# Attention on one core: three buffers for the two parts of the probabilities, and the rotation's weights in blocks of 128 columns

## The chip, the cores and the metric

The kernel runs on one core of a Trainium2 chip. What counts is the device time of one execution in microseconds (us); the times shown are those of single executions, and their median is taken.

## What is computed

The inputs are x (8 batches of 512 tokens with 576 channels) and one conditioning vector of 576 numbers per batch. The work is one transformer block with adaptive layernorm, and after it a rotation in a subspace of 64 dimensions:

```python
ada = silu(c) @ W_ada + b_ada                  # six vectors of 576 per batch
h = modulate(layernorm(x), shift_msa, scale_msa)
q, k, v = split(h @ W_qkv + b_qkv)             # 16 heads of 36
attn = softmax(q @ k.T * 36 ** -0.5)
x = x + gate_msa * ((attn @ v) @ W_proj + b_proj)
h = modulate(layernorm(x), shift_mlp, scale_mlp)
x = x + gate_mlp * (gelu(h @ W_fc1 + b_fc1) @ W_fc2 + b_fc2)
U, _ = qr(P)                                   # 576 x 64
r = silu(cond) @ W.T + b                       # 2016 numbers per batch
R = expm(skew(r))                              # 64 x 64 per batch
out = x + (x @ U @ R - x @ U) @ U.T
```

All of it is in 32-bit floats. Products that need the full precision are made of two parts: a number is split in a rounded part (hi, type fp32r) and the rest (lo), and the parts are multiplied one by one.

## The kernel before

There are three stages: the set-up, the attention of all batches, and the MLP with the rotation. The change lies in the attention.

**The attention** is a pipeline written out by hand. A batch has 64 slots (SLOTS): slot n is key tile n % 4 of head n // 4. Each engine has a function slot(b, n) that issues its part of the slot, in a fixed order, and the engines wait for each other by counting semaphores. Batches -1, 0, 7 and 8 are unrolled, 1 to 6 run in hardware loops. What the engines do for slot n:

- PE (line 1065): at n % 4 == 3 it transposes the row maxima of a later head (transpose_max), at n % 4 == 1 the output of the head before (transpose_o). Then it makes the scores of slot n + 10 for the maximum (scores_for_max, line 1021) and the scores of slot n + 2 (scores, line 1037; it waits for pf of slot n, which reads the same PSUM bank). Then come the units of the slot, and last values (lines 1048 and 1049): phi and plo of slot n times the values, into the bank O.
- ACT (line 766): phi = exp(scores), rounded (line 735), then pf = exp(scores) in full (line 738). At n % 4 == 0 it copies O of the finished head to ots (take_o, line 745, after values of slot n - 1), at n % 4 == 3 it copies the transposed maxima to mrow (copy_mrow, line 753). Then it makes the rounded parts of the unit that ended in slot n - 1.
- DVE (line 882): the row maximum of slot n + 9 (line 862), plo = pf - phi (line 869), at n % 4 == 2 the division's inputs (read_o), then the rest parts of the unit of slot n - 1 (gated, line 845, for a unit p), the statistics of the next x in slots 36 to 39 (line 244) and its normalisation in slots 40 and 41.
- POOL (line 671): the division, the addition of the projected rows to x and their store (add_x, lines 667 and 669), the load of the next x in slot 32 (line 237), in slot 39 the inverse roots of the next x's variances (lines 253 and 255), and in slots 4h + 3 one elimination step of the QR factorisation (cholesky_step and sign_step), which PE's broadcast_row (line 997) of the following head waits for.
- SP (line 527): it moves the parts of q and k from qkhi and qklo to the heads' tiles qs and ks by DMA (line 546), and it loads the rotation's weights (line 521).

**phi, pf and plo have two buffers each**, by n % 2. phi and plo of slot n are written when values of slot n - 2 is done, pf of slot n when plo of slot n - 2 is done.

**Units** are the batch's other matmuls: "qk" (9 tiles of the projections to q and k), "v" (8 halves), "tr" and "p" (transposition of the attention's output and its projection, for the batch before), "ln" (transposition of the next normalised x), "el" (the elimination's broadcast) and "rv". FIRST_SLOT (line 82) says in which slot each starts; most go over two slots. All share the two PSUM banks G[0] and G[1] in turn: a unit starts only when the unit two places before it has been read by DVE (g_free).

**The unit "rv"** makes r = silu(cond) @ W.T + b for all 8 batches, a block of columns at a time. The padded W has 4096 columns. A unit takes 256 of them (rotation_rows, line 1000): two groups of 5 matmuls with weights of 128 x 128 from wrot, and 8 columns of silu(cond) streamed. There are two such units in a batch, in slots 10 and 33. DVE copies the result to vT (take_rotation, line 852), which the last stage reads. wrot has one buffer: SP waits in slot n + 2 until the matmuls of the unit of slot n are done, and then loads the next block (512 KB and 65 KB):

```python
def load_wrot(b, i):
    cols = bass.ds((2 * b + i) * (2 * PAR), 2 * PAR)
    sp.dma_start(wrot[:, 0:KT, :], w_rot[0:KT * PAR, cols]...)
    sp.dma_start(wrot[0:REM + 1, KT, :], w_rot[KT * PAR:C + 1, cols])
```

SP works in order. Its moves for a head h wait until the scores of head h - 4 are done, since there are four tiles for q and for k, so a load of wrot stands behind such waits, and later moves stand behind the load.

Of the kernel before, what the change touches and what calls it, by code (L numbers as in the profile page):

```python
# [12 lines left out]
KT = 4  # L13
# [54 lines left out]
def last_tile(h):  # L68
# [33 lines left out]
def shift(unit):  # L102

    if unit[0] in ("tr", "p"):
        return -1
    if unit[0] in ("el", "rv"):
        return 0
    early = {"ln": True, "v": unit[1] == 0, "qk": unit[1] < EARLY_QK}[unit[0]]
    return 1 if early else 0


def is_there(b, n):

    return not isinstance(b, int) or 0 <= b * SLOTS + n < BATCH * SLOTS
# [38 lines left out]
def build(nc, x, cond_t, w_ada, b_ada, w_qk, b_qk, w_v, b_v, w_proj, b_proj, w_fc1, b_fc1, w_fc2,  # L153
# [18 lines left out]
    with every:  # L172
# [246 lines left out]
        mrow = [sb(acts, f"mrow{i}", [TT, PAR], fp32r) for i in range(2)]  # L419
        pf = [sb(acts, f"pf{i}", [PAR, TOKENS]) for i in range(2)]  # L420
        phi = [sb(acts, f"phi{i}", [PAR, TOKENS], fp32r) for i in range(2)]
        plo = [sb(acts, f"plo{i}", [PAR, TOKENS], fp32r) for i in range(2)]
        ots = [sb(acts, f"ots{i}", [2 * HD + 1, TOKENS]) for i in range(2)]
# [11 lines left out]
        scaled = sb(acts, "scaled", [RANK, 2 * RANK])  # L435
        wrot = sb(acts, "wrot", [PAR, KT + 1, 2 * PAR])
# [75 lines left out]
        with nc.Block() as block:  # L512
            @block.sync
            def _(sp):
# [4 lines left out]
                def load_wrot(b, i):  # L519

                    cols = bass.ds((2 * b + i) * (2 * PAR), 2 * PAR)
                    sp.dma_start(wrot[:, 0:KT, :], w_rot[0:KT * PAR, cols].rearrange("(k p) n -> p k n", p=PAR)).then_inc(wrot_in, 16)
                    sp.dma_start(wrot[0:REM + 1, KT, :], w_rot[KT * PAR:C + 1, cols]).then_inc(wrot_in, 16)
# [3 lines left out]
                def slot(b, n):  # L527
                    for _, i in [u for u in units(b, ENDS_AT.get(n - 2, [])) if u[0] == "rv"]:
                        if not isinstance(b, int) or 2 * b + i + 1 < 2 * BATCH:
                            sp.wait_ge(g_full, g_use(b, ("rv", i)) + 1)  # L530
                            alone(sp)
                            load_wrot(b + (i + 1) // 2, (i + 1) % 2)
# [159 lines left out]
            def _(act):  # L692
# [37 lines left out]
                def probabilities(b, n):  # L730

                    act.wait_ge(s_full, b * SLOTS + n + 1)
                    if is_there(b, n - 2):
                        act.wait_ge(pv, b * SLOTS + n - 1)
                    act.activation(phi[n % 2][:, :], S[n % 2][:, :], ACT.Exp, scale=SCALE).then_inc(exp_hi, 1)  # L735
# [55 lines left out]
            def _(dve):  # L791
# [60 lines left out]
                def take_rotation(it, i):  # L852
                    u = ("rv", i)
                    dve.wait_ge(g_full, g_use(it, u) + 1)
                    dve.tensor_copy(vT[:, bass.ds((2 * it + i) * 2, 2), :],
                                    G[g_bank(it, u)][:, 0:2 * BATCH].rearrange("p (k b) -> p k b", b=BATCH)).then_inc(g_free, 1)
# [7 lines left out]
                def p_los(b, n):  # L864
                    dve.wait_ge(exp_f, b * SLOTS + n + 1)
                    dve.wait_ge(exp_hi, b * SLOTS + n + 1)
                    if is_there(b, n - 2):
                        dve.wait_ge(pv, b * SLOTS + n - 1)
                    dve.tensor_tensor(plo[n % 2][:, :], pf[n % 2][:, :], f32(phi[n % 2][:, :]), ALU.subtract).then_inc(p_lo, 1)  # L869
# [46 lines left out]
            def _(pe):  # L916
# [83 lines left out]
                def rotation_rows(it, i):  # L1000
                    u = ("rv", i)
                    pe.wait_ge(g_free, g_use(it, u) + 1)
                    pe.wait_ge(wrot_in, (2 * it + i) * 32 + 32)
                    alone(pe)
                    for k in range(2):
                        for t in range(KT + 1):
                            mm = pe.matmul(G[g_bank(it, u)][:, k * BATCH:(k + 1) * BATCH], wrot[:, t, k * PAR:(k + 1) * PAR], siluT[:, t, :],
                                           start=(t == 0), stop=(t == KT))
# [31 lines left out]
                def values(b, n):  # L1040
# [7 lines left out]
                    pe.matmul(O[0:2 * HD + 1, :], v, phi[n % 2][:, :], start=(kt == 0), stop=False)  # L1048
                    pe.matmul(O[0:2 * HD + 1, :], v, plo[n % 2][:, :], start=False, stop=(kt == TT - 1)).then_inc(pv, 1)  # L1049
# [736 lines left out]
```

## Time and profile before

| | |
|---|---|
| median of 3 executions | 2692.27 us (2688.56 to 2693.1) |
| profiled execution, its own time | 2695.13 us |
| its span, first to last instruction | 2693.5 us |
| attention, batch 0 to batch 7 | to 1481 us |
| PE busy over the span | 2381.8 us (88%) |
| DVE, ACT, POOL busy | 1433.2, 1097.7, 772.7 us |
| mean granted TensorE clock | 0.939 |
| q1 queue (SP and ACT): packets, MB | 77056, 110.35 |

The profile comes from one execution. Busy time counts what an engine executes; "<-" names what ended the idle time before an instruction. The granted clock is 1.00 where PE runs at 2.4 GHz and 0.50 where it runs at 1.2 GHz.

### The profile page before, as it was taken

Reading aid. Unit: us, or ns where it says so; the run is one execution under the profiler, and the core shown is the slowest. Engines: PE = TensorE matmul, PEld = TensorE weight load, DVE = VectorE, ACT = ScalarE, POOL = GpSimd, SP = SyncE. Lnnn points to the kernel's source line nnn. Section 1 sums busy time; section 2 is a strip of 40 time slices with the busy share of each in tenths; the row PEclk is TensorE's granted clock in tenths of the full one; section 3 lists DMA queues with packets and bytes.
Section 4 is the critical chain, followed back from the end, with each engine's and each line's share of the span. In section 5 each row is a group of like instructions: output and inputs, shape, how many; then the busy total and the mean of one; then the engine's idle time right before and its main releaser. Section 6 shows DMA issues by size and latency. Waiting matters only on the chain. (4 is left out here: it accounts for less than half of the span.)

```text
span 2693.5 us, 48930 instructions
## 1 busy us (share of the span) xinstructions
PE 2381.8 (88%) x15081; PEld 2048.1 (76%) x15081; DVE 1433.2 (53%) x2978; ACT 1097.7 (41%) x2362; POOL 772.7 (29%) x1547
## 2 busy tenths in 40 slices
PE   5698988988989789798998467999999999999998
PEld 1465766756767567576675457999999999999998
DVE  3577676676776766767766473333333333333332
ACT  1265555555555555555655122222222222222221
POOL 1043343343444344334445481111111111111110
PEclk9799989989989899898998688999999999999998
DMA  7122122231222222212221141010101010110100
GB/s 224 43 75 78 54 80 66 63 96 43 86 72 58 76 67 68 89 54 74 75 66 55 62 122 50 27 43 27 39 27 39 27 38 28 38 36 30 36 25 27
DMA packets 90196, 160.52 MB, mean 60 GB/s; under 512 B 22832, under 2 KB 34176, under 8 KB 89920
## 3 DMA queue, kind: packets, MB, share of 16 engines
q1 hardware_dynamic: 77056, 110.35, 14.2%
q0 software_dynamic: 11856, 46.60, 5.3%
q8 instruction: 143, 2.34, 0.4%
q14 instruction: 117, 0.96, 0.1%
q10 hardware_dynamic: 1024, 0.26, 0.0%
HBM read 80.10 MB, written 20.16 MB: 37 GB/s over the span
## 5 line engine op out<-in xcount | busy, mean ns | idle before, releaser
L1649 PE MATMUL bank<-h2T,w 128*128 128x256 f32 x4032 | 531.1, 283 | 9.3 <-issue 6.5
L1649 PEld LDWEIGHTS bank<-h2T,w 128*128 128x128 f32 x4032 | 508.0, 191 | 10.9 <-issue 7.6
L1558 DVE TENSOR_TENSOR glo<-bank,ghi 128x256 fp32r<-128x256 f32 x288 | 122.3, 425 | 688.2 <-ACT bank L1525 688.2
L1662 PE MATMUL bank<-w,ghi 128*128 128x288 f32 x2304 | 476.5, 298 | 0.4
L1524 ACT ACTIVATE ghi<-bank,b 128x256 fp32r<-128x256 f32 x288 | 137.1, 476 | 687.9 <-PE bank L1649 687.8
L869 DVE TENSOR_TENSOR plo<-pf,phi 128x512 fp32r<-128x512 f32 x512 | 365.3, 713 | 87.5 <-ACT pf L738 82.5
L735 ACT ACTIVATE phi<-bank 128x512 fp32r<-128x512 f32 x512 | 303.1, 592 | 252.0 <-PE bank L1049 226.5
L862 DVE TENSOR_REDUCE negm<-bank 128x1 f32<-128x512 f32 x512 | 349.5, 683 | 101.4 <-PE bank L1021 87.7
L1662 PEld LDWEIGHTS bank<-w,ghi 128*128 128x128 f32 x2304 | 367.2, 189 | 2.5 <-DVE x2T L1568 2.0
L1662 PE MATMUL bank<-w,glo 128*128 128x288 f32 x1152 | 340.8, 296 | 0.0
L738 ACT ACTIVATE pf<-bank 128x512 f32<-128x512 f32 x512 | 303.2, 592 | 0.0
L954 PE MATMUL bank<-hT,wqk 128*128 128x512 f32 x1008 | 260.3, 398 | 2.9 <-DVE hT L815 2.9
L1021 PE MATMUL bank<-ks,qs 108*128 108x512 f32 x512 | 237.8, 465 | 19.3 <-issue 12.9
L1048 PE MATMUL bank<-phi,vv 128*73 128x512 f32 x512 | 226.8, 443 | 30.0 <-DVE plo L869 25.3
L1037 PE MATMUL bank<-qs,ks 109*128 109x512 f32 x512 | 223.2, 436 | 14.2 <-ACT pf L738 13.2
L954 PEld LDWEIGHTS bank<-hT,wqk 128*128 128x128 f32 x1008 | 191.9, 191 | 47.5 <-DVE hT L815 3.3
L1662 PEld LDWEIGHTS bank<-w,glo 128*128 128x128 f32 x1152 | 216.4, 188 | 0.0
L1049 PE MATMUL bank<-plo,vv 128*73 128x512 f32 x512 | 212.6, 415 | 0.0
L942 PEld LDWEIGHTS bank<-wv,hT 128*128 128x128 f32 x896 | 136.8, 200 | 33.4 <-DVE qklo L827 19.0
L942 PE MATMUL bank<-wv,hT 128*128 128x288 f32 x896 | 149.8, 312 | 14.0 <-DVE qklo L827 10.2
L1021 PEld LDWEIGHTS bank<-ks,qs 108*128 108x128 f32 x512 | 104.1, 204 | 66.6 <-issue 28.8
L987 PE MATMUL bank<-wp,aT 128*128 128x288 f32 x832 | 137.5, 313 | 19.3 <-DVE qklo L827 10.6
(222 smaller groups left out, 3226.3 us busy)
## 6 DMA issues: line engine op xcount, KB each, us to landing
xln<-x POOLq DMA_DIRECT2D x16, 1152.0 KB, 6.8
qs<-qkhi SPq DMA_DIRECT2D x192, 72.0 KB
ks<-qkhi SPq DMA_DIRECT2D x192, 72.0 KB
wst<-w_fc POOLq DMA_DIRECT2D x34, 288.0 KB, 3.0
x_d<-xln POOLq DMA_DIRECT2D x32, 288.0 KB, 2.5
xa<-x_d SPq DMA_DIRECT2D x32, 288.0 KB, 2.8
xs<-x_d SPq DMA_DIRECT2D x16, 576.0 KB, 3.8
out<-xs SPq DMA_DIRECT2D x16, 576.0 KB, 2.9
```

The source lines that it names most:

```text
L735: act.activation(phi[n % 2][:, :], S[n % 2][:, :], ACT.Exp, scale=SCALE).then_inc(exp_hi, 1)
L738: act.activation(pf[n % 2][:, :], S[n % 2][:, :], ACT.Exp, scale=SCALE).then_inc(exp_f, 1)
L862: dve.tensor_reduce(negm[m // TT % 2][:, m % TT:m % TT + 1], M[m % 2][:, :], AX.X, ALU.max, negate=True).then_inc(m_read, 1)
L869: dve.tensor_tensor(plo[n % 2][:, :], pf[n % 2][:, :], f32(phi[n % 2][:, :]), ALU.subtract).then_inc(p_lo, 1)
L942: mm = pe.matmul(G[g_bank(it, u)][:, 0:HALF], hT[0:rows, a, tt * PAR:(tt + 1) * PAR], wv[0:rows, w, half * HALF:(half + 1) * HALF], start= ...
L954: mm = pe.matmul(G[g_bank(it, u)][:, :], wqk[0:rows, w, t * PAR:(t + 1) * PAR], hT[0:rows, a, :], start=first, stop=last)
L1021: pe.matmul(M[m % 2][:, :], qs[h % RING][0:STACK, qt * PAR:(qt + 1) * PAR], ks[h % RING][0:STACK, :], start=True, stop=True).then_inc(m_fu ...
L1037: pe.matmul(S[m % 2][:, :], ks[h % RING][:, kt * PAR:(kt + 1) * PAR], qs[h % RING][:, :], start=True, stop=True).then_inc(s_full, 1)
L1048: pe.matmul(O[0:2 * HD + 1, :], v, phi[n % 2][:, :], start=(kt == 0), stop=False)
L1049: pe.matmul(O[0:2 * HD + 1, :], v, plo[n % 2][:, :], start=False, stop=(kt == TT - 1)).then_inc(pv, 1)
L1649: mm = pe.matmul(F[ft % 2][:, 0:CH], w1[0:rows, w, ft * PAR:(ft + 1) * PAR], h[0:rows, a, :], start=(i == 0), stop=(i == len(FULL_PASSES) ...
L1662: mm = pe.matmul(Y[2 * tt + half][:, 0:HALF], g[ft % 2][:, span], w2[:, ft, w, half * HALF:(half + 1) * HALF], start=(ft == 0 and i == 0), ...
```

## The change

Three things are changed. phi and plo get a third buffer. PBUF gives the buffer of each slot: n % 3 for slots 0 to 59, then 0, 1, 2, 1. PBUF_BEFORE is the last slot that used the same buffer: three slots back in most cases, four for slots 0 and 2, two for slots 1 and 63. phi and plo of slot n now wait for values of that slot. pf keeps two buffers. Space comes from three places: wrot has 128 columns instead of 256, the tile scaled lies in a free part of carry, and mrow lies in partitions 96 to 99 of ots. The unit "rv" has 128 columns: there are four in a batch, in slots 10, 18, 30 and 56 (RV = 4), each with 5 matmuls, one copy by DVE of 8 columns and two loads (256 KB and 32.5 KB).

```diff
-              (54, ("v", 0, 1)), ..., (61, ("v", 0, 3)), (10, ("rv", 0)), (33, ("rv", 1))]
+              (54, ("v", 0, 1)), ..., (61, ("v", 0, 3)), (10, ("rv", 0)), (18, ("rv", 1)), (30, ("rv", 2)), (56, ("rv", 3))]
+RV = 4
...
+PBUF = [_n % 3 for _n in range(SLOTS - 4)] + [0, 1, 2, 1]
+PBUF_BEFORE = [next(_n - _d for _d in range(1, SLOTS) if PBUF[(_n - _d) % SLOTS] == PBUF[_n]) for _n in range(SLOTS)]
...
-        mrow = [sb(acts, f"mrow{i}", [TT, PAR], fp32r) for i in range(2)]
...
-        phi = [sb(acts, f"phi{i}", [PAR, TOKENS], fp32r) for i in range(2)]
-        plo = [sb(acts, f"plo{i}", [PAR, TOKENS], fp32r) for i in range(2)]
-        ots = [sb(acts, f"ots{i}", [2 * HD + 1, TOKENS]) for i in range(2)]
+        phi = [sb(acts, f"phi{i}", [PAR, TOKENS], fp32r) for i in range(3)]
+        plo = [sb(acts, f"plo{i}", [PAR, TOKENS], fp32r) for i in range(3)]
+        ots_full = [sb(acts, f"ots{i}", [PAR, TOKENS]) for i in range(2)]
+        ots = [ots_full[i][0:2 * HD + 1, :] for i in range(2)]
+        mrow = [ots_full[i][96:96 + TT, 0:PAR].bitcast(fp32r) for i in range(2)]
...
-        scaled = sb(acts, "scaled", [RANK, 2 * RANK])
-        wrot = sb(acts, "wrot", [PAR, KT + 1, 2 * PAR])
+        scaled = carry[0:RANK, BLOCKS * BATCH:BLOCKS * BATCH + 2 * RANK]
+        wrot = sb(acts, "wrot", [PAR, KT + 1, PAR])
...
-                    cols = bass.ds((2 * b + i) * (2 * PAR), 2 * PAR)
+                    cols = bass.ds((RV * b + i) * PAR, PAR)
...
-                        if not isinstance(b, int) or 2 * b + i + 1 < 2 * BATCH:
+                        if not isinstance(b, int) or RV * b + i + 1 < RV * BATCH:
...
-                            load_wrot(b + (i + 1) // 2, (i + 1) % 2)
+                            load_wrot(b + (i + 1) // RV, (i + 1) % RV)
...
-                    if is_there(b, n - 2):
-                        act.wait_ge(pv, b * SLOTS + n - 1)
-                    act.activation(phi[n % 2][:, :], S[n % 2][:, :], ACT.Exp, scale=SCALE).then_inc(exp_hi, 1)
+                    if is_there(b, PBUF_BEFORE[n]):
+                        act.wait_ge(pv, b * SLOTS + PBUF_BEFORE[n] + 1)
+                    act.activation(phi[PBUF[n]][:, :], S[n % 2][:, :], ACT.Exp, scale=SCALE).then_inc(exp_hi, 1)
...
-                    if is_there(b, n - 2):
-                        dve.wait_ge(pv, b * SLOTS + n - 1)
-                    dve.tensor_tensor(plo[n % 2][:, :], pf[n % 2][:, :], f32(phi[n % 2][:, :]), ALU.subtract).then_inc(p_lo, 1)
+                    if is_there(b, PBUF_BEFORE[n]):
+                        dve.wait_ge(pv, b * SLOTS + PBUF_BEFORE[n] + 1)
+                    dve.tensor_tensor(plo[PBUF[n]][:, :], pf[n % 2][:, :], f32(phi[PBUF[n]][:, :]), ALU.subtract).then_inc(p_lo, 1)
...
-                    for k in range(2):
-                        for t in range(KT + 1):
-                            mm = pe.matmul(G[g_bank(it, u)][:, k * BATCH:(k + 1) * BATCH], wrot[:, t, k * PAR:(k + 1) * PAR], siluT[:, t, :],
-                                           start=(t == 0), stop=(t == KT))
+                    for t in range(KT + 1):
+                        mm = pe.matmul(G[g_bank(it, u)][:, 0:BATCH], wrot[:, t, :], siluT[:, t, :], start=(t == 0), stop=(t == KT))
```

take_rotation and values change in the same way: one block of 8 columns, and phi[PBUF[n]] and plo[PBUF[n]] for the n % 2 ones.

## Rows read from the trace of the kernel before

**Rows 1.** Windows of batches 4 and 5, and of a stretch of the MLP; columns named first.

```profile
core 0: us, PE busy (x) PEld busy (x) DVE busy (x) ACT busy (x) POOL busy (x), PEclk, DMA share, GB/s
...
803.30:977.60 174.30, 151.68 (x798) 117.64 (x797) 124.16 (x238) 96.01 (x196) 73.69 (x178) 0.94 0.24 71
977.60:1154.90 177.30, 154.97 (x799) 120.08 (x798) 124.34 (x238) 96.11 (x196) 71.64 (x176) 0.92 0.24 70
...
1742.00:1809.00 67.00, 66.94 (x537) 66.70 (x537) 21.99 (x59) 18.43 (x48) 9.71 (x13) 1.00 0.12 39
```

**Rows 2.** Waits in batches 1 to 6: engine, line, who ended them, total us, times, longest.

```profile
ACT phi L735 <- PE bank L1049: 175.6, 108, 6.3
...
PE bank L997 <- POOLq L631: 22.3, 9, 6.1
...
PE bank L1048 <- DVE plo L869: 17.0, 17, 2.3
...
PE bank L1037 <- ACT pf L738: 8.3, 18, 3.0
...
DVE stats L244 <- DMA xln<-x: 5.6, 6, 1.7
```

**Rows 3.** Timeline, slots 17 to 19 of batch 4: start us, us, engine, line, idle before.

```profile
859.25 0.60 ACT L735 ACTIVATE phi<-bank 128x512 fp32r<-128x512 f32 x1 [1.62 <-PE bank L1049]
...
860.37 0.69 DVE L869 TENSOR_TENSOR plo<-pf,phi 128x512 fp32r<-128x512 f32 x1 [0.25 <-ACT pf L738]
...
861.24 0.27 ACT L753 ACTIVATE mrow<-bank 4x128 fp32r<-4x128 f32 x1 [0.91 <-PE bank L1029]
...
862.08 0.48 PE L1048 MATMUL bank<-phi,vv 128*73 128x512 f32 x1
```

**Rows 4.** Timeline, slots 30 to 36 of batch 4.

```profile
889.56 0.45 DVE L845 TENSOR_TENSOR xo<-bank,gate 128x288 f32<-128x288 f32 x1
...
897.22 0.41 PE L997 MATMUL bank<-chol,pick 128*128 128x64 f32 x2 [0.79 <-POOLq L631]
...
897.83 0.86 POOL L237 DMA_DIRECT2D xln<-x  x1 [0.91 <-POOL chol L629]
...
903.99 0.82 DVE L244 BATCH_NORM_STATS2 stats<-xln 128x6 f32<-128x288 f32 x2 [0.45 <-DMA xln<-x]
```

**Rows 5.** Timeline, slots 39 and 40 of batch 4.

```profile
912.31 0.46 PE L1048 MATMUL bank<-phi,vv 128*73 128x512 f32 x1 [1.74 <-DVE plo L869]
...
919.60 0.66 PE L997 MATMUL bank<-chol,pick 128*128 128x64 f32 x2 [6.14 <-POOLq L631]
```

**Rows 6.** Groups by line, whole trace: the matmuls of the rotation.

```profile
L1007 PE MATMUL bank<-siluT,wrot 128*128 128x8 f32 x320 | 37.9, 256 | 0.3 <-DVE qklo L827 0.2
```

**Rows 7.** Timeline, slots 56 and 57 of batch 4.

```profile
960.90 0.45 PE L1048 MATMUL bank<-phi,vv 128*73 128x512 f32 x1 [0.21 <-ACT ots L745]
...
962.49 0.49 PE L1037 MATMUL bank<-qs,ks 109*128 109x512 f32 x1 [0.36 <-ACT pf L738]
```

**Rows 8.** Timeline of the SP queue in batch 4.

```profile
847.36 0.41 SPq L522 DMA_DIRECT2D wrot<-w_rot  x1
...
882.32 1.48 SPq L546 DMA_DIRECT2D ks<-qkhi  x2
...
897.71 0.58 SPq L546 DMA_DIRECT2D qs<-qkhi  x1
```

**Rows 9.** Windows, columns as in rows 1: a load of wrot, then the load of x.

```profile
848.40:850.90 2.50, 2.50 (x18) 2.26 (x18) 1.59 (x4) 0.13 (x1) 2.02 (x6) 1.00 0.84 266
897.00:904.00 7.00, 6.46 (x38) 5.10 (x39) 4.59 (x11) 3.01 (x7) 4.45 (x11) 1.00 0.72 231
```

**Rows 10.** Windows of batch 5: the rotation of slot 10, and what follows.

```profile
1010.60:1014.00 3.40, 3.40 (x30) 3.16 (x29) 1.29 (x3) 0.00 (x0) 1.83 (x5) 1.00 0.22 62
1014.00:1017.40 3.40, 3.40 (x15) 3.21 (x14) 1.38 (x2) 1.24 (x3) 0.00 (x0) 0.50 0.01 2
```

**Rows 11.** Waits of PE: batch 0 up to slot 34.

```profile
PE bank L1048 <- DVE plo L869: 2.4, 5, 0.6
```

More of the change, by code:

```diff
@@ L854, in take_rotation @@
                     dve.wait_ge(g_full, g_use(it, u) + 1)
-                    dve.tensor_copy(vT[:, bass.ds((2 * it + i) * 2, 2), :],
-                                    G[g_bank(it, u)][:, 0:2 * BATCH].rearrange("p (k b) -> p k b", b=BATCH)).then_inc(g_free, 1)
+                    dve.tensor_copy(vT[:, bass.ds(RV * it + i, 1), :],
+                                    G[g_bank(it, u)][:, 0:BATCH].unsqueeze(1)).then_inc(g_free, 1)
                 def row_max(b, m):
@@ L1002, in rotation_rows @@
                     pe.wait_ge(g_free, g_use(it, u) + 1)
-                    pe.wait_ge(wrot_in, (2 * it + i) * 32 + 32)
+                    pe.wait_ge(wrot_in, (RV * it + i) * 32 + 32)
                     alone(pe)
-                    for k in range(2):
-                        for t in range(KT + 1):
-                            mm = pe.matmul(G[g_bank(it, u)][:, k * BATCH:(k + 1) * BATCH], wrot[:, t, k * PAR:(k + 1) * PAR], siluT[:, t, :],
-                                           start=(t == 0), stop=(t == KT))
+                    for t in range(KT + 1):
+                        mm = pe.matmul(G[g_bank(it, u)][:, 0:BATCH], wrot[:, t, :], siluT[:, t, :], start=(t == 0), stop=(t == KT))
                     mm.then_inc(g_full, 1)
@@ L1047, in values @@
                     v = vv[:, kt, h, 0:2 * HD + 1]
-                    pe.matmul(O[0:2 * HD + 1, :], v, phi[n % 2][:, :], start=(kt == 0), stop=False)
-                    pe.matmul(O[0:2 * HD + 1, :], v, plo[n % 2][:, :], start=False, stop=(kt == TT - 1)).then_inc(pv, 1)
+                    pe.matmul(O[0:2 * HD + 1, :], v, phi[PBUF[n]][:, :], start=(kt == 0), stop=False)
+                    pe.matmul(O[0:2 * HD + 1, :], v, plo[PBUF[n]][:, :], start=False, stop=(kt == TT - 1)).then_inc(pv, 1)
                 def transpose_o(b, n):
```

2 rows, old and new, of the table FIRST_SLOT are left out of this document.

## The prediction

> **What bounds the kernel now.** I began with the page: 2693.5 us of span, PE busy for 2381.8 us of it. The windows say where the rest lies. In the MLP, PE is busy for 66.94 of 67 us at the full clock, and nothing in the change touches that stage. A batch of the attention takes 174.3 or 177.3 us, with PE busy for 152 or 155 us at a granted clock of 0.94 or 0.92 [rows 1]. So all there is to win is some 22 us of idle PE in a batch, and the slow clock.
>
> Next the waits. ACT waits for the values matmul before phi for 175.6 us in six batches, 108 times. This is the wait that the third buffer aims at. But PE itself waits only 17.0 us for plo and 8.3 us for pf in six batches; POOL's elimination alone costs it 22.3 us in one of its two forms [rows 2]. The question is thus not how long ACT waits but whether PE ever waits for ACT's lateness.
>
> **The third buffer.** I looked at the place where it acts. phi of slot 19 waits 1.62 us for values of slot 17. Its plo is nevertheless done at 861.06, and PE takes it at 862.08 only: 1.0 us to spare. An earlier phi does not carry over to slot 20 either, because ACT then waits for the maxima in slot 19 (mrow, 0.91 us idle), which PE transposes after values of slot 18 [rows 3]. The order of ACT's work sets this. At n % 4 == 3 it waits behind values of slot n - 1 for mrow, and at n % 4 == 0 behind values of slot n - 1 for ots. So phi of the slots with n % 4 equal to 0 and 1 is held by a wait that is at least as late as the one removed. Only the slots 2 and 3 of each head can move, and there PE mostly has a unit to work on.
>
> Where does PE wait for plo, then? The largest case is slot 39, 1.74 us [rows 5], and it belongs to another chain, described next. The rest is short. In batch 0, which has no units tr and p to fill the slots, PE waits 2.4 us for plo, five times [rows 11]; most of these stand at slots 2 and 3 of a head, and I take 2 us as won. Batch 7 is light too; I take 1 us. Steady batches: 0. Sum: **-3 us**. Bounds: 0, and (17.0 + 8.3) x 8/6 = 34 us if every such wait went [rows 2]; I take a value near the lower end because rows 3 show the slack.
>
> **The chain of slots 30 to 40.** The end of this stretch isn't set by PE. DVE multiplies the last projected rows (889.56), POOL adds and stores them, does an elimination step and issues the load of the next x at 897.83. DVE finds x at 903.99, after 0.45 us of idle [rows 4]. From there it runs without a pause through the statistics of four tiles, POOL inverts the variances, does its next elimination step, and PE waits 6.14 us for it, until 919.60 [rows 5]. PE work that moves inside slots 30 to 40 therefore costs and brings nothing; a later x costs in full. In six batches DVE waits 5.6 us for x, each time [rows 2], so x is on the path in every batch.
>
> **The rotation's units, PE.** Sixteen units took 37.9 us (the trace records each f32 matmul as two, so 320), 2.37 us a unit [rows 6]; a new one has half, 1.18 us. Slot 10 loses 1.18, slot 18 gains 1.18: zero. Slot 33 loses 2.37 and slot 30 gains 1.18, perhaps with 0.4 us of wait for DVE's read of the bank at 890.01, all inside the chain: zero, covered by the 7.9 us of PE's waits in slots 39 and 40 [rows 5]. Slot 56 gains 1.18 where nothing went away. It fills waits of 0.21 us (ots) and 0.36 us (pf of slot 57) [rows 7], so 0.61 us remains: 7 batches, **+4.3 us** (batch 7 is covered by POOL waits). Bounds: 0 and 8 x 1.18 = 9.4 us. The later units wait for DVE's copy of the new one, 8 columns, behind a plo that is made anyway: zero.
>
> **SP and the loads.** There are 64 loads of wrot instead of 32, half as large. One pair takes SP 0.41 us and some 0.34 us more [rows 8]. The load for slot 18 stands where today's does, at 847.36, 12 us ahead of the slot [rows 3, 8]. The load for slot 30 goes in front of the moves of head 10 at 882.32 [rows 8]. It delays them by 0.75 us of issue and about a microsecond of transfer; the scores that need them come in slot 30, so if they are late, it is inside the covered stretch: zero. The next batch's first load is issued in slot 58 and has more than ten slots. The load after slot 30 is the one that matters. SP is held by the scores of slot 35 and three moves, the third of which is issued at 897.71 and takes 0.58 us [rows 8]. So SP reaches the load at 898.3 or up to 1.5 us later, as PE then has slot 30's unit behind it, and x is in flight from 897.83 [rows 4]. Today no block of wrot is loaded then. The engines already move 231 GB/s in that window [rows 9]; 288.5 KB more at this rate are 1.28 us. Bounds of the delay of x: 0 and 1.28 us; I take 0.7 us, as only the later part of x's transfer meets it. Seven batches load an x: **+4.9 us** (0 to 9.0).
>
> A load in 1024-byte pieces ran at 266 GB/s [rows 9]; the new pieces have 512 bytes. The Trainium skill ("DMA: Bandwidth & Descriptors", Specifications) says that transfers from 512 bytes up go at line rate, and by that a block takes half of today's time; if instead each piece cost the same, a block would last as long as today's, and the delay could reach 2.2 us. No run here shows it.
>
> **The clock.** In batch 5 the stretch with the rotation of slot 10 has the granted clock at 1.00, and the next 3.40 us are at 0.50, the level of 1.2 GHz, though PE never paused [rows 10]. Such a stretch follows four of the eight units in slot 10. Work in it takes twice as long, 1.7 us lost each, 6.8 us in all. PE streams only 8 columns per matmul in a rotation. Half as much of it in a row should bring the clock down less often. I take **-5 us**, with -10 us and +10 us as bounds, the latter if the new blocks of slots 18 and 56 do it as well. The stretches after slot 33 lie in the covered part and count zero.
>
> **The sum.** -3 + 4.3 + 4.9 - 5 = +1.2 us against the profiled execution's 2695.1, or 2696.3. That execution lies 2.9 us above the median of the three runs, so 2693.4 is the median to expect, which I round to 2693. 0.2% of the time, 5.4 us, is about what a measurement of this kernel can tell from no change; this is inside it. That the buffer does in effect nothing for PE is part of this forecast.
>
> **Rivals.**
> - The clock gains more. Batch 5 took 3.0 us longer than batch 4 [rows 1], and their work is the same. If four batches come down by 3.0 us, with the buffers' 3 us, slot 56 at +4.3 and x not delayed, the sum is -12 - 3 + 4.3 = -10.7, or 2681.5 as a median. For it: rows 10. Against: in batch 5 a slow stretch stood before the rotation too. The Trainium skill ("TensorE: Matmul & The Clock Gate", A second HAM failure mode) says that frequent short idle times between groups of matmuls make the clock go down and up; by this rule fewer waits would win more than their length.
> - The waits go after all. ACT and DVE come earlier by up to 1.6 us in half of the slots, and the units' own waits for them shorten. If half of the 34 us of waits for plo and pf goes, the sum is -17 + 4.3 + 4.9 - 5 = -12.8, or 2679. Against: rows 3, and the in-order waits for mrow and ots.
> - Slower: the load after slot 30 delays x by the full 1.28 us (+9.0), and the clock gives nothing. Sum 9.0 + 4.3 - 3 = +10.3, or 2702.5. It decides from 0.6 us of delay on, if the clock gives nothing. For it: DVE waits for x already. Against: x is issued 0.6 to 2 us ahead of it. The Trainium skill ("DMA: Bandwidth & Descriptors", Queues, rings and completion order) says that an engine goes round its queues packet by packet, so that two loads in flight slow each other; it speaks for this case.
>
> **The chances.** The forecast has 0.40 (0.31 within 0.2%, 0.04 faster, 0.05 slower), the clock 0.20, the waits 0.11, the slower rival 0.24, and 0.05 is left for a result near zero from other causes. Faster: 0.04 + 0.20 + 0.11 = 0.35. Same: 0.31 + 0.05 = 0.36. Slower: 0.29. The range goes from 2670 (the second rival with the clock's bound of -10 and x on time: -22.7) to 2708 (the slower rival with slot 56 at its bound: +15.4). The forecast's own range is 2687 to 2699.
>
> **What would show it.** In the changed profile: ACT's wait for L1049 before phi falls by more than half, while PE's waits for plo and pf in batches 1 to 6 fall by less than 8 us of 25.3. PE's wait at L997 in slot 40 grows by about 1 to 2 us, as less work lies before it. DVE's wait for x grows from 5.6 us to about 15 (it comes earlier, x later). The four rotation units last 1.2 us each, with fewer stretches at 0.50 behind slot 10. I am wrong if the gaps before values and scores vanish and batches shorten by over 1 us, if the moves of head 10 stop PE for longer than the covered stretch holds, or if x lands at the same distance from its issue as before.

## The result, and the profile after

The kernel after took 2684.11 us in the median of 8 runs (2678.22 to 2690.46), the kernel before 2693.18 us in 8 runs on the same chips. The ratio is 0.9965, with an interval from 0.9951 to 0.9978: faster by 5.9 to 13.2 us. The forecast was 2693, inside the noise of before; the result lies in its range (2670 to 2708) but on the faster side, for which I had given 0.35. The profiled execution took 2683.11 us, with a span of 2681.5 us: 12.0 us below the span before.

The windows of batches 4 and 5 and of the MLP, in the kernel after, columns as in [rows 1]:

```profile
core 0: us, PE busy (x) PEld busy (x) DVE busy (x) ACT busy (x) POOL busy (x), PEclk, DMA share, GB/s
798.80:972.80 174.00, 151.30 (x799) 116.47 (x797) 124.28 (x240) 96.55 (x196) 72.77 (x179) 0.94 0.25 71
972.80:1146.50 173.70, 151.15 (x799) 116.04 (x798) 124.24 (x240) 96.54 (x196) 71.32 (x176) 0.95 0.25 71
1730.00:1797.00 67.00, 66.94 (x537) 66.70 (x536) 21.71 (x59) 18.53 (x48) 9.70 (x13) 1.00 0.12 39
```

The MLP is unchanged. Batch 4 is 0.3 us shorter, batch 5 is 3.6 us shorter. The idle time of PE did not shrink: 174.00 - 151.30 = 22.7 us in batch 4, where it was 22.6 [rows 1]. In batch 5 PE is busy for 151.15 us in place of 154.97, at a clock of 0.95 in place of 0.92. So the gain in these two batches is less busy time of PE, not less waiting.

The waits of batches 1 to 6 in the kernel after (engine, line, who ended them: us, times, longest), ACT first, then PE and DVE:

```profile
ACT ots L759 <- PE bank L1033: 213.1, 94, 4.9
ACT ots L751 <- PE bank L1053: 65.0, 79, 2.5
ACT phi L741 <- PE bank L1041: 46.0, 22, 6.3
...
ACT phi L741 <- PE bank L1053: 9.7, 6, 1.6
```

```profile
PE bank L1052 <- DVE plo L875: 26.4, 32, 2.3
...
PE bank L1003 <- POOLq L637: 18.8, 6, 5.7
PE bank L1003 <- POOLq L595: 14.8, 4, 5.2
...
PE bank L1041 <- ACT pf L744: 6.1, 10, 3.0
```

```profile
DVE stats L249 <- DMA xln<-x: 6.9, 6, 1.6
```

The wait of phi for values fell from 175.6 us [rows 2] to 9.7. It is exactly what the third buffer aims at, and the first two experiments show that nothing came of it. The copy of the maxima (here under the name ots, L759, as mrow now lies in that tile) waits 213.1 us for PE's transpose, where it waited 118.3 before. For the most part ACT waits one instruction later. PE's waits for plo rose from 17.0 to 26.4 us.

Now the place of the rotation. The first two rows are the timeline of slot 18 in batch 4, then the groups by line:

```profile
853.56 1.18 PE L1012 MATMUL bank<-siluT,wrot 128*128 128x8 f32 x10
...
855.48 0.26 ACT L759 ACTIVATE ots<-bank 4x128 fp32r<-4x128 f32 x1 [3.70 <-PE bank L1033]
```

```profile
L1012 PE MATMUL bank<-siluT,wrot 128*128 128x8 f32 x320 | 38.6, 251 | 3.5 <-DVE prow L856 3.5
```

Slots 10 and 11 of batch 5, as windows, first of the kernel before, then of the kernel after:

```profile
1009.35:1019.00 9.65, 9.65 (x57) 8.89 (x56) 3.86 (x7) 2.32 (x5) 3.35 (x10) 0.76 0.12 34
```

```profile
1002.70:1009.10 6.40, 6.40 (x47) 5.86 (x46) 4.02 (x9) 1.35 (x3) 3.95 (x11) 1.00 0.23 66
```

PE is busy without a gap in both, as the profile counts it. The unit accounts for 1.18 us of the 3.25 us between them; the rest is the clock, 0.76 against 1.00. In the kernel before, slots 10 and 11 take 7.5 us in three of batches 1 to 7 and 9.0 to 9.6 in the other four; after, they take 6.4 in six and 7.0 in one, where a stretch at 0.50 had begun ahead of the unit, in slot 9.

x, at last. The timeline of slots 33 to 36 of batch 4 in the kernel after answers [rows 4]:

```profile
891.65 0.86 POOL L242 DMA_DIRECT2D xln<-x  x1 [0.91 <-POOL chol L635]
...
894.63 0.40 SPq L528 DMA_DIRECT2D wrot<-w_rot  x1
...
898.81 0.82 DVE L249 BATCH_NORM_STATS2 stats<-xln 128x6 f32<-128x288 f32 x2 [1.59 <-DMA xln<-x]
```

The block is issued 3.0 us behind x, not 0.6 to 2. From the issue of x to the statistics it takes 6.8 us in the mean of batches 1 to 6 before and 6.9 us after.

**A table by stretch.** The end of each values matmul (L1049 before, L1053 after) cuts the attention into slots. Below are sums of us over batches 0 to 6, and all of batch 7, of one profiled execution of each kernel. It tells more than the total, because the time up to the end of slot 0 of batch 0, the same code in all, is between 122.2 and 130.2 us in these executions. The lower rows belong to the experiments.

```
kernel                        10,11  18-30  31-40  49-63  others  batch 7
before                         54.6  211.2  215.7  248.5   471.0   151.7
after                          42.0  230.8  201.5  250.1   470.5   147.9
e1_two_buffers                 41.7  230.5  202.0  249.7   472.6   146.4
e2_phi_three_old_rotation      53.9  211.1  218.4  247.7   470.3   153.5
e3_slot_39                     41.8  230.6  199.6  249.9   467.8   147.0
e7_old_rotation_30_39          35.4  231.3  202.1  247.8   470.5   148.5
e4_half_left_out               42.5  211.0  213.2  247.3   466.2   145.9
e5_each_unit_twice             57.1  253.9  196.6  262.0   466.9   151.2
e9_old_rotation_10_39          52.2  211.2  212.4  247.4   470.7   147.7
e10_slots_30_39_late_load      35.4  231.1  203.2  249.3   471.4   147.1
e11_slots_39_40                35.1  211.1  242.3  248.9   470.4   150.3
e12_after_block_later          41.6  230.4  199.4  249.9   472.0   147.8
e13_slot_33_for_30             41.4  217.7  210.7  249.7   470.2   148.5
e14_slots_33_39                35.1  211.2  217.3  248.0   464.9   149.3
e15_10_33_39_40                42.3  211.0  212.8  248.3   473.9   148.1
```

One execution moves a column by 1 to 3 us ("others" by up to 5). So I take before and e2 as one kernel, and after, e1 and e12 as another; their medians don't differ by more than the noise (e1 and e2 below). Their means differ by -12.5 in slots 10 and 11, +19.4 in 18 to 30, -16.1 in 31 to 40, +1.8 in 49 to 63, +1.0 in the others and -5.2 in batch 7: -11.6 us. By batch, +1.3 of the change in slots 18 to 40 stands in batch 0, +2.0 in batches 1 to 6; without slot 18's new unit (0.1 us in batch 0, 1.07 in each later one) that is +1.2 and -4.4.

### The profile page after: what moved, and what is told of

Read it like the earlier page. It is cut to its first block and busy times, and to the rows that moved or that the text cites. A ratio compares the mean times of both kernels' runs of the same rounds, so it can differ in the third digit from the quotient of the medians.

```text
span 2681.5 us, 49135 instructions
## 1 busy us (share of the span) xinstructions
PE 2365.1 (88%) x15081; PEld 2036.1 (76%) x15081; DVE 1428.6 (53%) x2994; ACT 1098.9 (41%) x2362; POOL 766.5 (29%) x1547
## 5 line engine op out<-in xcount | busy, mean ns | idle before, releaser
L1562 DVE TENSOR_TENSOR glo<-bank,ghi 128x256 fp32r<-128x256 f32 x288 | 122.2, 424 | 688.5 <-ACT bank L1529 688.5
L744 ACT ACTIVATE pf<-bank 128x512 f32<-128x512 f32 x512 | 310.0, 605 | 0.2 <-DVE plo L875 0.2
L1053 PE MATMUL bank<-plo,vv 128*73 128x512 f32 x512 | 211.3, 413 | 0.0
L1502 POOL TENSOR_TENSOR xs<-xs,x2T 128x288 f32<-128x288 f32 x64 | 49.5, 807 | 360.5 <-DVE x2T L1572 360.5
```

What stands on the lines that cost most here:

```text
L744: act.activation(pf[n % 2][:, :], S[n % 2][:, :], ACT.Exp, scale=SCALE).then_inc(exp_f, 1)
L1053: pe.matmul(O[0:2 * HD + 1, :], v, plo[PBUF[n]][:, :], start=False, stop=(kt == TT - 1)).then_inc(pv, 1)
```

## The experiments

All ratios are against the kernel before, from interleaved runs on the same chip.

**Which part of the change?** Two buffers in the kernel after:

```diff
-PBUF = [_n % 3 for _n in range(SLOTS - 4)] + [0, 1, 2, 1]
+PBUF = [_n % 2 for _n in range(SLOTS)]
```

> The changed kernel with PBUF = n % 2, so that phi and plo use two buffers and wait for slot n - 2 as before, with the new rotation units kept. Theory R (the gain is the rotation's: shorter units in slot 10, less of them at 1.2 GHz behind it): the time stays near the changed kernel's 2684 us, ratio to the kernel before 0.996 to 0.998, and the stretch of slots 10 and 11 still takes 6.4 us instead of 7.5 to 9.6. Theory B (the gain is the third buffer's): the time goes back to 2693 us or a few us above it, as the unit in slot 56 costs 0.6 us a batch; ratio 1.000 to 1.002.

Measured: 2683.58 us, ratio 0.9972 (0.9961 to 0.9982). The gain is there without the third buffer.

Three buffers for phi, two for plo, and the rotation of before (256 columns, slots 10 and 33) in the kernel after:

```diff
-(10, ("rv", 0)), (18, ("rv", 1)), (30, ("rv", 2)), (56, ("rv", 3))]
-RV = 4
+(10, ("rv", 0)), (33, ("rv", 1))]
+RV = 2
...
-        plo = [sb(acts, f"plo{i}", [PAR, TOKENS], fp32r) for i in range(3)]
+        plo = [sb(acts, f"plo{i}", [PAR, TOKENS], fp32r) for i in range(2)]
```

> The other half alone: phi has three buffers (plo stays at two, since DVE's row maximum of slot n + 9 already waits for something later than values of slot n - 2), and the rotation is that of the kernel before, 256 columns in slots 10 and 33. Theory R: 2690 to 2693 us, ratio 0.999 to 1.000, with the stretches at 1.2 GHz behind slot 10 still there in about half of the batches. Theory B: 2684 us, ratio 0.9965. In both, ACT's wait for values before phi falls from 175.6 us in batches 1 to 6 to under 20.

Measured: 2692.83 us, ratio 1.000 (0.9989 to 1.0011). What was tried is a third phi; a third plo with the old rotation was not. In e1 ACT waits 155.6 us for values before phi, in e2 8.1 us, in batches 1 to 6; this wait has no effect on the time that these runs can tell (ratio within 0.11%, 3 us).

**The clock and the length of a unit.** The kernel before with half of each unit left out: half of the rotation isn't computed.

```diff
-                    for k in range(2):
+                    for k in range(1):
```

> This is the kernel before with the second half (128 of 256 columns) of each of the 16 rotation units left out on PE; DVE copies the first half twice. Loads, slots and buffers stay. It leaves out half of the rotation. Theory C (a unit of 1.2 us in a row doesn't bring the clock down, one of 2.37 us does in half of the cases): slots 10 and 11 take 6.4 us in every batch in place of 7.5 to 9.6, and no stretch at 0.50 follows slot 10. With slot 33 of batch 7, that is 2676 to 2680. Rival W (only the work itself counts; the clock falls as often as before): 1.18 us for each of 8 batches plus 1.2 in batch 7, 2682 to 2684, and two to five stretches at 0.50 still follow slot 10.

Measured: 2665.24 us, ratio 0.9894 (0.9879 to 0.9909), more than either theory gave. Slots 10 and 11 fell by 12.1 us in batches 0 to 6, as in the kernel after (-12.6), and no stretch at 0.50 stands behind slot 10. Slots 18 to 40 give 4.0 us more (against the mean of before and e2) and batch 7 another 6.7. 4 us more lie in the others, where nothing was changed; one execution moves as much there, but the median is as low, and I leave it open.

The kernel after with each unit computed twice in a row:

```diff
-                    for t in range(KT + 1):
-                        mm = pe.matmul(...)
+                    for _twice in range(2):
+                        for t in range(KT + 1):
+                            mm = pe.matmul(...)
```

> This is the kernel after with each 128-column unit computed twice in a row, 2.37 us on PE, the length of today's unit before the change; the values are the same. Theory C (the length in a row brings the clock down): stretches at 0.50 stand again behind slots 10 and 18 in about half of the batches; 23 uncovered units (slots 10, 18, 56) give 27 us, eight such stretches at 1.7 to 3 us another 14 to 24: 2725 to 2735. Rival W (the clock went up for another reason, such as other work around the unit): 2684 + 27 = 2708 to 2713, with hardly a stretch at 0.50 behind these slots.

Measured: 2732.56 us, ratio 1.0148 (1.0133 to 1.0164), inside theory C. Stretches at 0.50 stand again behind slot 10 in five of eight batches, and behind slot 18 in seven. Batch 5 of this kernel as windows, the stretch with the unit of slot 10 and the one behind it, as in [rows 10]:

```profile
1034.40:1037.80 3.40, 3.40 (x28) 3.25 (x26) 1.73 (x3) 0.00 (x0) 2.42 (x7) 0.92 0.31 89
1038.40:1041.80 3.40, 3.40 (x14) 2.90 (x13) 1.55 (x3) 1.35 (x3) 0.00 (x0) 0.50 0.01 2
```

PE is busy for 3.40 of 3.40 us in both, as the profile counts it. With e4 and e5 it is shown for slots 10 and 18: a unit of 2.37 us in a row is often followed by a stretch at 0.50, one of 1.18 us isn't. Behind long units in slot 10 it stands in 11 of 24 batches (before, e2, e9), behind short ones in none of 56 (after, e1, e3, e4, e12, e13, e15). Elsewhere a short unit isn't always free of it. Behind slot 33 a stretch of 3.4 us stands in one batch of eight in each of e4, e13 and e15. In batch 0, in the four kernels with a short unit in slot 30 (after, e1, e3, e12), a stretch begins before that unit ends; PE had been idle for 0.4 to 0.7 of the 4 us up to that unit's end, so the unit's part in it is open. The stretch lasts 6.8 us in after and e1, where slots 30 to 40 of batch 0 take 33.3 us, and 3.4 us in e3 and e12, where they take 31.7.

The Trainium skill ("TensorE: Matmul & The Clock Gate", HAM oscillation — how this bites in real kernels) puts the fall of the clock down to idle time of PE. By that, 3.40 busy us in a row keep it at 1.00. The two windows of e5 show the opposite: it fell without a pause in them, behind matmuls of 8 columns. The page's rule fits only the pauses, such as the one in slot 40.

**How much do slots 30 to 40 cover?** The fourth unit of the kernel after in slot 39:

```diff
-(30, ("rv", 2)), (56, ("rv", 3))]
+(30, ("rv", 2)), (39, ("rv", 3))]
```

> The changed kernel with the fourth rotation unit in slot 39 instead of 56. If slots 30 to 40 end when POOL's step after the statistics of x ends, whatever PE does, PE's 1.2 us there are covered, and slots 49 to 56 lose 0.6 us a batch: 2679 us, 5 us under the changed kernel, ratio 0.9945 to 0.995. The rival, that PE's own work counts in that stretch: no gain or a loss, 2684 to 2688 us.

Measured: 2680.82 us, ratio 0.9957 (0.9944 to 0.997). That is near the first theory's 2679, but the interval overlaps that of the kernel after. The table bears it out: slots 18 to 40 take 430.2 us against 431.5 (the mean of after, e1 and e12), so the unit in slot 39 costs nothing. Slots 49 to 63 take 249.9 in both, since slot 54 took 1.8 us longer in one batch of e3; without it they would be 1.8 us shorter.

The kernel before with its 256-column units in slots 30 and 39:

```diff
-(10, ("rv", 0)), (33, ("rv", 1))]
+(30, ("rv", 0)), (39, ("rv", 1))]
```

> The kernel before (two buffers, rotation units of 256 columns) with the two units in slots 30 and 39 instead of 10 and 33, so that all of the rotation lies in the covered stretch. Theory R with a covered stretch: slots 10 and 11 lose 2.37 us of work in each of 8 batches (19 us) and the slow clock behind it (7 us), the load of 590 KB after slot 30 may hold x back by 1 us a batch: 2667 to 2675 us, ratio 0.990 to 0.993. Theory B says nothing of it: by it alone the work is the same and the time stays at 2693 us less what slot 10 gives. If the stretch isn't covered: 2690 us or more.

Measured: 2678.01 us, ratio 0.9944 (0.9932 to 0.9956). It lies below the kernel after, with intervals that overlap slightly, and short of what was expected. From the issue of x to the statistics it took up to 9.0 us in batches 1 to 6, and I put that down to the 577 KB block in flight beside x. e10 loads that block later:

```diff
-                        if not isinstance(b, int) or 2 * b + i + 1 < 2 * BATCH:
+                        if i == 1 and (not isinstance(b, int) or 2 * b + i + 1 < 2 * BATCH):
...
                             if h not in seen:
+                                if (t, h) == (7, 13):
+                                    sp.wait_ge(g_full, g_use(b, ("rv", 0)) + 1)
+                                    alone(sp)
+                                    load_wrot(b, 1)
```

> This is the kernel before with its 256-column units in slots 30 and 39, as in the run with 2678.0, but SP issues the block for slot 39 some 3 to 5 us later, behind the moves of head 12, so that x is nearly there. Theory X (the 577 KB block in flight beside x is what made x late there, by about 1.3 us a batch): from the issue of x to the statistics 6.8 us again in place of 6.6 to 9.0, and 2668 to 2673. Rival Y (x is late for another reason, such as its own issue or the moves): 2676 to 2679.

Measured: 2676.33 us, ratio 0.9942 (0.9929 to 0.9956). Theory X falls: the block now goes out over 8 us behind x, and the statistics still start up to 9.2 us behind its issue in the same batches. x itself lands 5.8 to 6.7 us behind its issue there (6.0 to 6.6 in e7). The timeline of DVE in batch 5 of e10 shows where the rest goes:

```profile
1065.87 0.20 DVE L854 COPY prow<-bank 64x64 f32<-64x64 f32 x1
1066.00 0.67 DVE L866 TENSOR_REDUCE negm<-bank 128x1 f32<-128x512 f32 x1
1066.60 0.67 DVE L873 TENSOR_TENSOR plo<-pf,phi 128x512 fp32r<-128x512 f32 x1
1067.20 0.68 DVE L866 TENSOR_REDUCE negm<-bank 128x1 f32<-128x512 f32 x1
1067.80 0.67 DVE L873 TENSOR_TENSOR plo<-pf,phi 128x512 fp32r<-128x512 f32 x1
1068.40 0.81 DVE L244 BATCH_NORM_STATS2 stats<-xln 128x6 f32<-128x288 f32 x2
```

There is no idle time in front of the statistics: x has landed, and DVE, which works in order, gets there late. I read it so that the unit in slot 30 held up the slots whose maxima and plo stand ahead of them. Such a unit then costs what DVE's order makes of it: slots 18 to 40 take 433.4 us in e7.

The kernel before with only the second unit moved, from 33 to 39:

```diff
-(10, ("rv", 0)), (33, ("rv", 1))]
+(10, ("rv", 0)), (39, ("rv", 1))]
```

> This is the kernel before with one edit: the second 256-column unit stands in slot 39 in place of 33 (slot 10 stays; two buffers). The block for slot 10 is then loaded after slot 39, with x long there. Theory R (slot 33 is not as well covered as I said: in batch 7, which has no next x, nothing covers it, and in the others it holds up the chain a little): batch 7 is about 4 us shorter, the others 0.3 to 0.7 each: 2685 to 2689. Rival Z (slot 33 was covered, all of the gain is behind slot 10): 2691 to 2694.

Measured: 2682.34 us, ratio 0.9958 (0.9945 to 0.9972). Slots 18 to 40 take 423.6 us against 428.2 (the mean of before and e2), and batch 7 is 4 to 6 us shorter. So slot 33 was not covered everywhere. 2.5 of the 4.6 us stand in batch 0: its slots 18 to 40 take 55.0 us in before and in e2, and 52.5 in e9. The issue of x and the statistics of batch 0, first in before, then in e9:

```profile
196.58 0.88 POOL L237 DMA_DIRECT2D xln<-x  x1 [0.63 <-POOL chol L587]
...
204.80 0.81 DVE L244 BATCH_NORM_STATS2 stats<-xln 128x6 f32<-128x288 f32 x2
```

```profile
192.20 0.88 POOL L237 DMA_DIRECT2D xln<-x  x1 [0.63 <-POOL chol L587]
...
198.53 0.82 DVE L244 BATCH_NORM_STATS2 stats<-xln 128x6 f32<-128x288 f32 x2 [0.25 <-DMA xln<-x]
```

x lands 6.4 us behind its issue in before, but DVE gets to it after 8.2; without the unit it waits for x and starts after 6.3. So in batch 0 x isn't on the path, and the unit holds up DVE. Batch 7 has no next x and no pause in slot 40; its slots 31 to 40 before the change, and the stretch behind the unit in them:

```profile
1402.30:1430.50 28.20, 27.12 (x135) 21.09 (x135) 18.57 (x34) 15.21 (x31) 12.74 (x31) 0.88 0.19 54
1420.20:1427.00 6.80, 6.80 (x22) 4.98 (x22) 3.30 (x6) 3.00 (x7) 2.71 (x10) 0.50 0.17 47
```

PE is idle for 1.1 of 28.2 us, so the unit's 2.96 us and what the clock of 0.50 costs in the rest of these 6.8 us are paid nearly in full: in e9 slots 18 to 40 of batch 7 take 53.6 us in place of 59.0. After the change this stretch takes 23.3 us.

The load beside x, by itself, in the kernel after: the same edit of SP as in e10, for the block behind slot 30's unit (`i != 2`, and load_wrot(b, 3) among the moves).

> This is the kernel after; only the load of the block behind slot 30's unit (288.5 KB) is issued later by SP, among the moves of tile 7, behind the wait for the scores of head 13, when x has landed. Theory N (as read in the profile after: the block is issued 3.1 us after x and costs x 0.1 us): 2683 to 2685. Rival X (the term of the prediction, 0.7 us of delay in 7 batches, is in the 2684.1): 2678 to 2680, and from the issue of x to the statistics 6.2 us in place of 6.9.

Measured: 2681.49 us, between the ranges of the two theories, ratio 0.9959 (0.9945 to 0.9972) against the 0.9965 of the kernel after. From the issue of x to the statistics 6.8 us against 6.9. The intervals overlap, so a small cost isn't excluded by the totals; by the distance it is 0.1 us a batch, not 0.7 (single batches lie between 6.6 and 7.4 us in these two kernels, so even the 0.1 may be chance).

The place of the third unit, 33 in place of 30:

```diff
-(30, ("rv", 2)), (56, ("rv", 3))]
+(33, ("rv", 2)), (56, ("rv", 3))]
```

> This is the kernel after with its third 128-column unit in slot 33 (where the second one was before the change) in place of 30. Theory P (of what the change does in slots 30 to 40, only the length of the unit counts, its place does not): 2683 to 2686. Rival Q (the place counts: a unit in slot 33 stands between the elimination's matmul and DVE's last work before the statistics, where DVE waited 1.25 us for it before): the statistics start 0.3 to 0.8 us later in each batch, 2686 to 2690.

Measured: 2681.69 us, ratio 0.9961 (0.9948 to 0.9974). Theory Q falls: a short unit in 33 is not dearer than in 30. Slots 18 to 40 take 428.4 us against 431.5, so it may be cheaper, and the median lies just below the range of theory P too.

**Both units where PE waits.** The kernel before with units in slots 39 and 40, the latter behind the elimination's matmul, and its block loaded among the moves:

```diff
-(10, ("rv", 0)), (33, ("rv", 1))]
+(39, ("rv", 0)), (40, ("rv", 1))]
```

> This is the kernel before (two buffers, 256-column units) with both units in the covered stretch, slot 39 and slot 40 behind the elimination's matmul; SP loads the block for slot 40 among the moves of tile 7, once slot 39's unit is done. From the runs so far: slot 10 free of its unit is worth 19 us in batches 0 to 6 and 3.7 in batch 7, slot 33 free of it 3.3 and 5.4. Theory V (the unit in slot 40 is hidden, as PE waits 18.7 us in six batches for the normalised x in slots 43 and 44): 2662 to 2668. Rival F (nothing hides it: 2.4 us in each of 8 batches): 2679 to 2684. Between the two: the part that isn't hidden.

Measured: 2697.44 us, ratio 1.0015 (1.0004 to 1.0027): slower, and outside both theories. PE's timeline in batch 5, slots 39 and 40:

```profile
1088.21 2.37 PE L1011 MATMUL bank<-siluT,wrot 128*128 128x8 f32 x20
...
1097.17 0.66 PE L1001 MATMUL bank<-chol,pick 128*128 128x64 f32 x2 [5.59 <-POOLq L635]
1097.63 4.38 PE L1011 MATMUL bank<-siluT,wrot 128*128 128x8 f32 x20
```

The same unit takes 2.37 us ahead of the pause and 4.38 us right behind it, where the granted clock is 0.50. The unit in slot 40 takes 4.27 to 4.41 us in all eight batches; the one in slot 39 takes 2.37 to 2.67 in six and 3.59 and 4.27 in two, in which the clock fell during or before it. The one behind the pause is paid in full: slots 31 to 40 take 242.3 us against the 212.4 of e9, which has the other one alone, so 4.3 us a batch.

The kernel before with units in slots 33 and 39; SP as in e10:

```diff
-(10, ("rv", 0)), (33, ("rv", 1))]
+(33, ("rv", 0)), (39, ("rv", 1))]
```

> This is the kernel before (two buffers, 256-column units) with its units in slots 33 and 39; SP loads the block for slot 39 among the moves of tile 7, as in the run with slots 30 and 39 and a late load. Theory V (slots 31 to 40 cover both): slots 10 and 11 are 19 us shorter in batches 0 to 6 and 3.7 in batch 7, slots 18 to 40 as before: 2668 to 2672. Rival K (the stretch has room for little more than one such unit behind slot 33; what slot 39 adds costs 0.5 to 1.2 us a batch): 2674 to 2680, no better than slots 30 and 39.

Measured: 2667.79 us, ratio 0.991 (0.9895 to 0.9924). This is theory V, and the best of the full kernels: 24 us below before and, by the ratios, 15 below the kernel after, with two buffers and long units. Slots 10 and 11 fall from 54.3 to 35.1 us, and slots 18 to 40 stay at 428.5: the second unit, in slot 39, is free. DVE waits for x three times in place of six (before: [rows 2]):

```profile
DVE stats L244 <- DMA xln<-x: 2.0, 3, 1.0
```

In the other three batches x has landed before DVE gets to it, and in all three the clock had fallen during or right behind the unit in slot 33. Three kernels have a long unit in slot 33: before, e2 and e14. In nine of their 18 batches 1 to 6 no stretch at 0.50 begins in slots 33 or 34; slots 30 to 40 take 31.5 us in the mean there, and 31.7 in e9 without that unit. There it is covered. In batches 2 and 4 of e2 and of e14 a stretch of 6.8 us begins while the unit runs, as it does in batch 7, and slots 30 to 40 take 32.8 to 34.3 us. The other five have a stretch of 3.4 us and take 32.0 in the mean. The unit and the statistics in batch 4 of e2:

```profile
893.74 3.64 PE L1013 MATMUL bank<-siluT,wrot 128*128 128x8 f32 x20
...
902.40 0.81 DVE L249 BATCH_NORM_STATS2 stats<-xln 128x6 f32<-128x288 f32 x2
```

The unit takes 3.64 us in place of 2.37, and the statistics start without a wait, 8.4 us behind the issue of x, which had landed after 6.5. No kernel without a long unit in slot 33 has one of 6.8 us there in batches 1 to 6. So slots 30 to 40 hide the unit, but not a slow clock of this length.

Last, short units in slots 10, 33, 39 and 40, the last one ahead of the elimination's matmul, with the blocks for slots 39 and 40 loaded among the moves:

```diff
-(10, ("rv", 0)), (18, ("rv", 1)), (30, ("rv", 2)), (56, ("rv", 3))]
+(10, ("rv", 0)), (33, ("rv", 1)), (39, ("rv", 2)), (40, ("rv", 3))]
...
-key=lambda at: (at[0], at[1][0] != "el"))
+key=lambda at: (at[0], at[1] != ("rv", 3), at[1][0] != "el"))
```

> This is the kernel after with its 128-column units in slots 10, 33, 39 and 40, the last one ahead of the matmul that waits for POOL's elimination, so that it uses the pause in place of following it. Theory A (a unit at 0.50 behind a pause costs nothing where it stands ahead of the longer wait): with slot 18 free (-8 us against the 2680.8 of slots 10, 18, 30, 39) and the unit of slot 40 hidden: 2671 to 2675. Rival B (its block, issued when slot 39's unit is done, lands behind the end of the wait, and the unit then runs at 0.50 on the path, as it did in slot 40 behind the wait): 2 to 4 us in each of 8 batches, 2689 or more.

Measured: 2673.11 us, ratio 0.9931 (0.9917 to 0.9945), as theory A has it. A short unit ahead of the pause is nearly free, even where it waits for its block (6.2 us in six batches) and runs at 0.50: slots 18 to 40 take 423.8 us, as in e9 (423.6). The long one behind it cost 4.3 us a batch.

## Why the prediction was wrong

The sum, term by term, for all eight batches. The measured value is the difference of the means named under the table; slot 18's unit is 1.07 us in each of batches 1 to 7 and 0.1 in batch 0, so 6.5 us in batches 0 to 6.

- **The third buffer, -3:** 0 (e1, e2). The mechanism was right: ACT waits in order, and phi's early start ends at the next wait. But I gave it 3 us for short waits of PE in batches 0 and 7, and with the third buffer neither batch is shorter by more than 0.4 us: 148.3 and 153.5 us in e2 against 148.2 and 151.7 before, 151.0 and 147.9 in the kernel after against 151.4 and 146.4 in e1. The totals alone couldn't tell 3 us from nothing. The bound of 34 us was far off.
- **Slots 10 and 18, 0 and -5 for the clock:** -12.5 + 6.5 in batches 0 to 6, -2.6 + 1.1 in batch 7, together -7.5. Some 6 of it are the clock: slots 10 and 11 lose 15.1 us in eight batches, of which half a unit in each makes 9.4 at most. This term held, and e4 and e5 show its cause. My worry of +10, that the new blocks of slots 18 and 56 bring the clock down too, didn't come true.
- **Slots 30 to 40, 0, and +4.9 for x:** this is the step that failed. In batches 0 to 6 it is 19.4 - 6.5 - 16.1 = -3.2. In batch 7 slots 18 to 40 went from 59.0 to 56.4 us; without slot 18's unit that is -3.7. Some -7 in all, 12 us from my sum. Two errors lie in it. First, the delay of x: it is 0.1 us a batch (e12), where I took 0.7. SP is held by the moves for longer than I reckoned, and the block goes out 3 us behind x, not 0.6 to 2. In batch 4 of the kernel after none of it has arrived 5.0 us behind the issue of x, when 914 of x's 1152 KB have. Second, "PE work that moves inside slots 30 to 40 costs and brings nothing" is false, and so is it that the stretches at 0.50 behind slot 33 count zero. Slot 33's unit costs 4.6 of its 16.6 us in batches 0 to 6 (e9 against the mean of before and e2), and all of it, with its clock, in batch 7. I had read "DVE waits for x" in batches 1 to 6 [rows 2] and said it of every batch; in batch 0 DVE comes late to an x that has landed, and in batch 7 there is no x. In batches 1 to 6 the cover holds for the unit and fails where the clock falls with it.
- **Slot 56, +4.3:** +1.8 in batches 0 to 6. I had subtracted the two waits that I saw in one batch; more of the unit was absorbed right behind it, as slot 57 is 2.3 us shorter in seven batches.

What was to show it: ACT's wait for values fell by more than half, and PE's waits for plo and pf didn't fall by 8 us; they rose from 25.3 to 32.5. Both were right. PE's wait in slot 40 was to grow; in batch 4 it went from 6.14 to 5.39. DVE's wait for x was to grow to 15 us and went to 6.9, and x landed at the same distance from its issue: the sign that I had named for being wrong. The rival with the clock gave 2681.5, near the result, but by -12 us of clock, with x on time. x was on time, the clock gave half of that, and the rest is slots 30 to 40. That its total came so near is luck.

The clock explains only part of the 4.4 us that batches 1 to 6 lose here: of the twelve of before and e2, two had the stretch of 6.8 us, at some 2 us each. How does more of PE's work come through, if DVE waits for x? In the kernel after x is issued 0.3 to 0.5 us earlier behind slot 28's values in each of batches 1 to 6. The timelines of batch 4, the same two small operations of the elimination, before and after:

```profile
892.61 0.69 DVE L869 TENSOR_TENSOR plo<-pf,phi 128x512 fp32r<-128x512 f32 x1
892.91 0.50 POOL L614 TENSOR_SCALAR small<-prow 64x1 f32<-64x1 f32 x1
...
895.02 0.84 POOL L624 TENSOR_SCALAR small<-chol,small,lower 64x1 f32<-64x1 f32 x1 [0.19 <-POOL scol L621]
895.12 0.69 DVE L869 TENSOR_TENSOR plo<-pf,phi 128x512 fp32r<-128x512 f32 x1 [1.06 <-ACT pf L738]
```

```profile
887.15 0.28 POOL L620 TENSOR_SCALAR small<-prow 64x1 f32<-64x1 f32 x1
...
889.37 0.33 POOL L630 TENSOR_SCALAR small<-chol,small,lower 64x1 f32<-64x1 f32 x1 [0.19 <-POOL scol L627]
```

Beside a plo of DVE such an operation takes 0.50 and 0.84 us, else 0.28 and 0.33. (One in between, L626 in the kernel after, meets a plo and takes 0.90 where L620 before took 0.57.) The unit in slot 30 shifts DVE's work so that one meeting less occurs. The Trainium skill ("SBUF — State Buffer", SBUF: two separate sides) says that DVE, in an operation with two inputs in SBUF, and GpSimd share a port pair, and that one blocks the other for a whole instruction; plo is such an operation, and these rows agree: the slow operation of 892.91 ends at 893.41, just behind the plo that ends at 893.30, and that of 895.02 at 895.86, behind 895.81. That this is why x starts earlier is read from the timelines and wasn't tried.

## What to carry to other kernels

Ask of a wait not how long it is but what stands behind it on the same engine: 166 us less waiting of ACT were worth nothing that could be measured, because the next instruction waited for the same engine. Before a stretch is called covered, look for the batches in which its cover is missing (here the first and the last), for each in-order engine whose work stands behind the shifted one, and for what the work does to the clock behind it. Fill a pause from its front: the same PE work was free ahead of the pause and cost nearly twice its length behind it. In this kernel the long rows of narrow matmuls were best put there.

## What the runs showed that I had not expected

- A row of 8-column matmuls of 2.37 us brings the granted clock to 0.50 though PE is busy throughout: behind slots 10 and 18 of e5 in 12 of 16 units, behind the same slots in the kernel after in none of 16.
- The same unit takes 4.38 us behind a pause of 5.59 us, and 2.37 us ahead of it (batch 5 of e11).
- Slots 30 to 40 hide a long unit in slot 33 (31.5 us), but not a stretch of 6.8 us at 0.50 that begins while it runs (32.8 to 34.3 us).
- A small operation of POOL takes 0.2 to 0.5 us longer beside a plo of DVE.
